# A causal attention kernel with experts: TensorE's work of one unit ordered by the shape of the array

### What does this kernel compute?

```python
xn = layernorm(x)                                   # x: (4, 512, 128)
kv = (xn @ w_kv_down) @ w_kv_up                     # (128,128), (128, 2048)
k, v = split(kv); q = xn @ w_q                      # 16 heads of 64
att = softmax(where(causal, q @ k.T * 64**-0.5, -inf))
attn = (att @ v) @ w_out                            # (1024, 128)
xhat = layernorm(xn); top1 = argmax(xn @ Wg.T)      # 8 experts
ffn = sum over e of (top1 == e) * (gelu((xhat*s_e + b_e) @ w1_e + b1_e) @ w2_e + b2_e)
out = x + attn + ffn
```

### What does the change do?

Within a unit TensorE now has three stretches: first all that contracts 64 rows (first maxima round, first score tile, second round, the other score tiles, third round), then what puts out 64 columns (denominators, product with the values), then the 128 by 128 work (turning the maxima, projections of queries, keys and values). The second and third score groups wait for other banks than before; the maxima rounds use four banks apart from the scores', the denominators go to `by` (shared with the first round and the projected queries), the product with the values to `bl`, the projected values to `bv`. ScalarE and VectorE follow that order. The second normalisation, of rows already normalised once, takes its variance from the first one's figures and is four multiplications by a scale on POOL; VectorE's second statistics are gone. The choice of the experts moves from the start to the last units. In the prologue queries, keys and values of unit 0 are projected ahead of the loop, as before, into other banks.

```diff
-        bl, bm = st[1][1], st[0][1]
+        bl, bv = st[1][1], st[0][1]
...
-        ROUNDS_X = (((bd, be), ((0, 3),)), ((bd, be), ((0, 2), (384, 0))), ((st[0][0], st[1][0]), ((0, 1),)))
+        ROUNDS_X = (((by, bd), ((0, 3),)), ((be, bq), ((0, 2), (384, 0))), ((bd, be), ((0, 1),)))
...
+            def normal_rows(b):
+                t = slice(b * TT, (b + 1) * TT)
+                nc.gpsimd.tensor_tensor(xhat[:, t, :], xn[:, t, :],
+                                        nrm2[:, 2, t].unsqueeze(2).to_broadcast([P, TT, C]), ALU.mult).then_inc(g_xhat, 1)
             for k in range(HEAD):
                 step(k, k)
+                if k == 0:
+                    variance_of_rows()
+                if k == 2:
+                    newton_of_rows()
+                if k >= 2:
+                    normal_rows(k - 2)
...
-                nc.scalar.activation(QH[i][:], bq[:], ACT.Copy).then_inc(a_q, 1)
...
-                nc.scalar.activation(rden[:], bl[:], ACT.Ln).then_inc(a_r, 1)
+                nc.scalar.activation(rden[:], by[:], ACT.Ln).then_inc(a_r, 1)
...
-            def step(u, k, first=False, prev=True, more=True, far=True):
+            def step(u, k, prev=True, more=True, far=True):
                 i = k % 2
-                if not first:
-                    exps(u, i)
-                if more:
-                    values(u + 1, (k + 1) % ROUND)
-                if far:
-                    high_queries_of(u + 2, i)
+                exps(u, i)
                 if prev:
                     reciprocal(u - 1)
                 if more:
                     max_rows(u + 1)
                 if far:
-                    high_keys_of(u + 2, i, bq)
+                    high_queries_of(u + 2, i)
+                    high_keys_of(u + 2, i)
+                if more:
+                    values(u + 1, (k + 1) % ROUND)
...
-                last.then_inc(v_x, 1)
+                    last.then_inc(v_x, 1)
...
                     maxima(u + 1, 2)
-                if far:
-                    low_queries_of(u + 2, i)
                 if norm:
                     invert(u - 1)
                     invert_more(u - 1)
                     kp = (k - 1) % ROUND
                     normalise(u - 1, 2 * (r if k else r - 1) + kp % 2, kp // 2)
                 if far:
-                    low_keys_of(u + 2, i, bq)
+                    low_queries_of(u + 2, i)
+                    low_keys_of(u + 2, i)
...
             for k in range(HEAD):
                 step(k, k, 0, norm=k > 0)
                 if k == 0:
                     dve.wait_ge(a_fold, 6)
                     low_queries(w_later[:, :, 0, :], w_later[:, :, 1, :], 2, PAIRS)
-                    ordered(statistics(xn, range(8, 12)))
-                if k == 1:
-                    ordered(statistics(xn, range(12, 16)))
-                    aggregate(range(NT))
-                    variance()
-                if k == 3:
-                    newton(1)
-                    normal(xhat, xn, range(0, 4)).then_inc(v_xhat, 1)
-                if k == 4:
-                    normal(xhat, xn, range(4, 10)).then_inc(v_xhat, 1)
-                if k == 5:
-                    normal(xhat, xn, range(10, 16)).then_inc(v_xhat, 1)
...
+                if k == ROUND - 2:
+                    choose()
...
-            def scores(u, i):
-                pe.wait_ge(a_m, u + 1)
-                pe.wait_ge(v_q, u + 1)
-                pe.wait_ge(v_k, u + 1)
-                for g, (bank_n, parts, _, _) in enumerate(GROUPS):
-                    if g == 1 and (not isinstance(u, int) or u > 1):
-                        pe.wait_ge(v_r, u - 1)
-                    if g == 2:
-                        pe.wait_ge(a_e, 6 * u + 2)
...
+            def score_tile(i, j, bank_n, c0, signal):
+                w = T - P * j
+                k = slice(j * P, (j + 1) * P)
+                for n, (left, right) in enumerate(((KH[i], QH[i]), (KH[i], QL[i]), (KL[i], QH[i]), (minus, mrow))):
+                    kk = slice(0, P) if left is minus else k
+                    for h in range(2):
+                        last = mm(st[h][bank_n][:, c0:c0 + w], left[HALF[h], kk], right[HALF[h], T - w:T],
+                                  start=n == 0, stop=n == 3)
+                        if n == 3 and signal:
+                            last.then_inc(s_st, 1)
...
-                    last = mm(bm[0:DH + 1, j * P:(j + 1) * P], mx[:, j, :], ident_r[:], start=True, stop=True)
+                    last = mm(be[0:DH + 1, j * P:(j + 1) * P], mx[:, j, :], ident_r[:], start=True, stop=True)
...
-                    last = mm(by[h * DH:(h + 1) * DH, P * j:T], VS[s][:, j, i * P + h * DH:i * P + (h + 1) * DH],
+                    last = mm(bl[h * DH:(h + 1) * DH, P * j:T], VS[s][:, j, i * P + h * DH:i * P + (h + 1) * DH],
...
+                    last = mm(bl[h * DH:(h + 1) * DH, P * j:T], VS[s][:, j, i * P + h * DH:i * P + (h + 1) * DH],
                               PR[i][h][:, c0:c0 + w], start=j == 0, stop=j == TT - 1)
                 if j == TT - 1:
                     last.then_inc(s_y, 1)
...
-            def step(u, k, r, first=False, prev=True, more=True, far=True):
+            def step(u, k, r, prev=True, more=True, far=True):
                 i = k % 2
                 kn, kf, kp = (k + 1) % ROUND, (k + 2) % ROUND, (k - 1) % ROUND
                 rn = r if k < ROUND - 1 else r + 1
                 rf = r if k < ROUND - 2 else r + 1
-                if not first:
-                    scores(u, i)
-                if first:
-                    project_v(kn)
-                    columns()
-                    logits()
-                    pe.wait_ge(v_fold, 5)
                 if more:
-                    pe.wait_ge(a_q, u + 2)
                     pe.wait_ge(a_k, u + 2)
+                    pe.wait_ge(v_q, u + 2)
                     max_round(1 - i, 0)
-                if more and not first:
-                    if kn == 0:
-                        pe.wait_ge(d_wv, 16 * rn)
-                    if prev and not (isinstance(u, int) and u < 2):
-                        pe.wait_ge(v_n, u - 1)
-                    project_v(kn)
+                pe.wait_ge(a_m, u + 1)
+                pe.wait_ge(v_k, u + 1)
+                if prev:
+                    pe.wait_ge(a_e, 6 * u)
+                score_tile(i, 0, 0, 0, True)
+                if more:
+                    pe.wait_ge(v_k, u + 2)
+                    max_round(1 - i, 1)
+                pe.wait_ge(a_v, u + 1)
+                if not isinstance(u, int) or u > 1:
+                    pe.wait_ge(v_n, u - 1)
+                score_tile(i, 1, 1, 0, False)
+                score_tile(i, 3, 1, 384, True)
+                pe.wait_ge(a_e, 6 * u + 2)
+                score_tile(i, 2, 0, 0, True)
+                if more:
+                    pe.wait_ge(v_x, 6 * (u + 1) + 3)
+                    max_round(1 - i, 2)
+                if prev:
+                    pe.wait_ge(g_s, 2 * u)
+                    if not more:
+                        pe.wait_ge(v_r, u - 1)
+                    denominators(1 - i)
+                    pe.wait_ge(a_e, 6 * u + 4)
+                    for j in range(TT):
+                        pv(kp, j)
+                if more:
+                    pe.wait_ge(v_x, 6 * (u + 1) + 6)
+                    turn_max()
                 if far:
                     if kf == 0:
                         pe.wait_ge(d_wqk, 16 * rf)
-                    if not first:
-                        pe.wait_ge(v_k, u + 2)
-                    pe.wait_ge(v_q, u + 2)
+                    if prev:
+                        pe.wait_ge(v_r, u)
                     project_q(kf)
+                    project_k(kf)
                 if more:
-                    pe.wait_ge(v_x, 3 * (u + 1) + 1)
-                    max_round(1 - i, 1)
-                    if first:
-                        pe.wait_ge(v_logit, 1)
-                        pe.wait_ge(v_xl, B)
-                    else:
-                        pe.wait_ge(a_e, 6 * (u + 1))
-                    max_round(1 - i, 2)
-                if prev:
-                    pe.wait_ge(a_e, 6 * u + 4)
-                    pe.wait_ge(g_s, 2 * u)
-                    if more:
-                        pe.wait_ge(a_v, u + 2)
-                    else:
-                        pe.wait_ge(v_n, u - 1)
-                    denominators(1 - i)
-                    for j in range(TT):
-                        pv(kp, j)
-                if more:
-                    pe.wait_ge(v_x, 3 * (u + 1) + 3)
-                    turn_max()
-                if far:
-                    pe.wait_ge(v_q, u + 3)
-                    project_k(kf, bq)
+                    if kn == 0:
+                        pe.wait_ge(d_wv, 16 * rn)
+                    pe.wait_ge(a_e, 6 * u + 3)
+                    project_v(kn)
```

(130 more changed lines are left out.)

4 lines of the change are left out of this document (2 added, 2 removed).

### What does the profiler show before the change?

The page is one execution under the profiler, slowest core; times in us unless marked ns, Lnnn a source line. Parts: engine busy times, 40 slices in busy tenths (PEclk is TensorE's granted clock), DMA queues, the critical chain, the costliest instruction groups (busy, mean ns, idle before and its releaser), DMA issues.

```text
span 407.0 us, 8594 instructions
## 1 busy us (share of the span) xinstructions
PE 382.1 (94%) x2828; PEld 259.3 (64%) x2828; DVE 293.8 (72%) x848; ACT 246.2 (60%) x467; POOL 219.8 (54%) x358
## 2 busy tenths in 40 slices
PE   0988799999999999999999999999999998999996
PEld 0576566666666666666666666666666665644774
DVE  4866597988777777777777777777777776486874
ACT  1724466666666666666666666666666665784771
POOL 4010565666666666666666666666666666641431
PEclk9976899999999999999999999999999999999999
DMA  8200000001000000020000000210000000300001
GB/s 238 54 0 2 0 2 4 0 2 53 27 2 2 2 2 2 0 79 0 0 0 0 0 0 0 92 37 0 0 0 0 0 0 1 99 6 2 24 28 52
DMA packets 11290, 8.23 MB, mean 20 GB/s; under 512 B 1506, under 2 KB 9860, under 8 KB 11268
## 3 DMA queue, kind: packets, MB, share of 16 engines
q1 hardware_dynamic: 11124, 7.88, 6.3%
q10 hardware_dynamic: 144, 0.07, 0.1%
HBM read 4.54 MB, written 1.05 MB: 14 GB/s over the span
## 4 chain that ended last, share of the span: by engine, by line
PE 72%; DVE 13%; issue 7%; ACT 5%; DMA 2%; SPq 0%; DVEq 0%; ACTq 0%
PE by L812 16%; PE st L788 16%; PE bd L798 6%; PE bq L757 6%; ACT PR L405 5%; PE st L820 5%; DVE be L586 5%; DVE bd L586 3%; PE st L941 3%; PE st L804 3%; PE st L819 3%; PE st L947 2%; PE st L942 2%; DVE mx L586 2%; DMA yT<-in_L_attn_w_kv_up_dram 2%
## 5 line engine op out<-in xcount | busy, mean ns | idle before, releaser
L309 POOL TENSOR_SCALAR_AFFINE_SELECT PR<-PR 128x256 f32<-128x256 f32 x128 | 49.4, 410 | 120.1 <-ACT PR L405 120.1
L586 DVE CUSTOM_DVE_ANT_0 bd<-bd,neg_qk 128x512 f32<-128x512 f32 (+2 forms) x96 | 48.5, 533 | 73.9 <-PE be L798 50.5
L405 ACT ACTIVATE PR<-st 128x512 f32<-128x512 f32 (+1 forms) x192 | 87.2, 530 | 21.0 <-PE st L788 20.7
L812 PE MATMUL by<-PR,VS 128*64 128x256 f32 (+3 forms) x512 | 74.6, 432 | 0.0
L313 POOL TENSOR_TENSOR PS<-PR 128x384 f32<-128x384 f32 x64 | 64.2, 1003 | 5.3
L812 PEld LDWEIGHTS by<-PR,VS 128*64 128x64 f32 x512 | 38.4, 137 | 44.1 <-issue 39.9
L586 DVE CUSTOM_DVE_ANT_0 be<-be,neg_qk 128x512 f32<-128x512 f32 (+2 forms) x96 | 50.5, 554 | 0.0
L788 PE MATMUL st<-QH,KH 64*128 64x512 f32 (+3 forms) x256 | 47.4, 367 | 3.0 <-ACT mrow L399 0.7
L319 POOL TENSOR_TENSOR PS<-PS,PR 128x256 f32<-128x256 f32 x64 | 47.3, 739 | 5.0
L399 ACT ACTIVATE mrow<-st 65x512 fp32r<-65x512 f32 x32 | 19.0, 594 | 44.2 <-PE st L804 44.2
L788 PE MATMUL st<-QL,KH 64*128 64x512 f32 (+3 forms) x256 | 42.3, 327 | 0.0
(11 more groups left out here) (233 smaller groups left out, 804.6 us busy)
## 6 DMA issues: line engine op xcount, KB each, us to landing
w_qk<-w_later SPq DMA_DIRECT2D x3, 512.0 KB, 3.1
yT<-in_L_attn_x_dram SPq DMA_DIRECT2D x4, 256.0 KB, 4.0
yT<-in_L_attn_w_kv_up_dram SPq DMA_DIRECT2D x4, 256.0 KB, 7.3
w_v<-w_later SPq DMA_DIRECT2D x3, 256.0 KB, 2.5
yT<-in_L_attn_w_q_dram SPq DMA_DIRECT2D x1, 512.0 KB, 7.6
w_later<-in_L_attn_w_out_dram SPq DMA_DIRECT2D x1, 512.0 KB
PR<-in_L_attn_x_dram SPq DMA_DIRECT2D x2, 256.0 KB, 3.1
VS<-in_L_attn_x_dram SPq DMA_DIRECT2D x2, 256.0 KB, 4.1
```

The source lines that it names most:

```text
L309: nc.gpsimd.affine_select(out=blocks, in_=blocks, compare_op=ALU.is_ge, fill=0.0, base=0, pattern=[[0, 2], [1, P]], channel_multiplier=-1) ...
L405: nc.scalar.activation(PR[i][h][:, c0:c0 + w], st[h][bank_n][:, 0:w], ACT.Exp).then_inc(a_e, 1)
L586: last = nc.vector.tensor_tensor_reduce(out=src[:, c0:c0 + w], in0=src[:, c0:c0 + w], in1=neg_qk[:, 512 - w:512], scale=1.0, scalar=-3.0e3 ...
L812: last = mm(by[h * DH:(h + 1) * DH, P * j:T], VS[s][:, j, i * P + h * DH:i * P + (h + 1) * DH], PR[i][h][:, c0:c0 + w], start=j == 0, stop ...
```

### What were the times without the change?

| | |
|---|---|
| median of the runs | 409.22 us |
| the profiled execution | 408.77 us |
| its span | 407.0 us |
| busy PE, DVE, ACT, POOL | 382.1, 293.8, 246.2, 219.8 us |
| shares of the chain that ended last | PE 72%, DVE 13%, issue 7%, ACT 5%, DMA 2% |
| granted TensorE clock, mean | 0.979 |
| one exponential, 128x512 or 128x256 (ACT) | 530 ns |
| copy of the maxima row (ACT) | 594 ns |
| copy of projected queries, keys or values (ACT) | 0.60 us |
| reciprocal of the denominators, first of two steps (ACT) | 597 ns |
| one bank's maximum over 128x512 (DVE) | 0.70 to 0.73 us |
| low part of queries or keys (DVE) | 0.69 us |
| inversion of the denominators, first step (DVE) | 0.68 us |

### What was predicted before the run?

The prediction took TensorE to bound the kernel. 409.2 us less 16 (0.5 in each of 31 units) and less 1 for VectorE's statistics gave 392 us, range 386 to 401 at 8 in 10.

### Did it help?

Run time went down by 6.3%.

The kernel after takes 383.73 us, the median of 4 runs (382.05 to 384.64), against 408.93 us before; the ratio is 0.9373 with a 95% interval of 0.9338 to 0.9409. The profiled execution took 384.27 us.

The account below looks back on a forecast made before the run.

Parts of the forecast that it names:

- TensorE bounds the kernel, and three waits can be filled: In the units TensorE sets the pace; moved work removes weight-load waits of 0.48 and 0.37 us and shrinks the 0.23.
- Which I put at 0.1 each: Cost in us of each change of array shape in TensorE's unit; five before the change, three after it.
- 8.95 us of matmuls: TensorE's matmul work in one steady 9.92 us unit, at the spacing the profile rows show; the change removes none.
- the lower bound of 9.25: Steady unit without the new head wait: 8.95 us of matmul work plus 0.3 for three changes of shape.
- A new wait at the unit's head, 0.15 us: TensorE waits at the head for copied projected queries and keys and VectorE's low queries, making the unit 9.40 us.
- The serial loop over three engines: Slower case: one shared bank makes the loop head wait, 0.4 us more per unit, 421 us; chance of slower 0.08.
- 0.5 us in each of 31 units: Gain per unit of the loop from the new TensorE order, 16 us in all.
- the same chain: The end after the units keeps its chain; the choice of experts moved there hides behind matmuls.
- Perhaps 1 us: Further gain in units 1 to 6 from the second statistics leaving VectorE.
- the 16 of the sum: The 16 us taken off 409.2 us for the gain of 0.5 us in each of 31 units.
- The dip of the clock stays: The 0.72 clock, placed in units 1 to 6, remains because the work ahead of it is hardly changed.

### Why was the prediction right in direction and too small in size?

**The main cause.** TensorE sets the pace of the 32 units, and the time fell because its order now has three changes of array shape in a unit instead of five and puts other work of the same shape over the wait for the exponentials. A unit fell from 9.92 to 9.26 us, 0.65 from start to start. With the new order and the old normalisation the kernel is 16.9 us faster than before; the other 8.7 us of the 25.6 come only when VectorE is also freed of the second normalisation. One pair of shape changes is worth some 0.35 to 0.43 us a unit. A small 128 by 128 matmul put into the middle of the 64-row stretch made the kernel take 395.5 us, the same matmul inside the 128 by 128 stretch 384.3 us, on the same chip; in the unit it cost 0.46 us, of which 0.11 is its own work. Where the pair stood before, the projection of the values lost 0.20 us and the scores lost 0.23. The cover for the exponentials is worth 0.24 us: with the second maxima round taken from between the score tiles the stretch up to the denominators grew by that. What little else the unit gained, 0.09 us, and the 0.11 of its new wait nearly cancel.

**"TensorE bounds the kernel, and three waits can be filled": right about the bound, wrong about what the waits were worth.** The weight loads had stood 0.48 us for the maxima, 0.37 for the copied maxima row and 0.23 for the exponentials; none of the three is left after the change. TensorE's share of the chain of waits rose from 72% to 88%. But the prediction took 0.47 us a unit for waits and 0.2 for two changes of shape. Of the waits only that for the exponentials was worth its length, 0.24 us. Ahead of the second maxima round the chain has 0.04 us of idle time, and ahead of the scores none. The weight load of the small matmul added to the 64-row stretch stands idle for 0.36 us with no other engine to wait for. So most of the 0.48 and the 0.37 lay under the change of shape and was no loss of its own.

**"Which I put at 0.1 each", of the changes of shape: half of what they cost.** No run had shown that figure. It measures about 0.2 (0.35 to 0.43 for a pair between 64 rows and 128 by 128; 0.35 for a pair between 64 rows and 64 columns, with the third maxima round moved, 393.3 us). I had counted 8.95 us of matmuls "at the spacing that the rows show", and that spacing must already have held part of that cost: the projection of the values took 0.91 us behind the first maxima round and takes 0.71 behind other projections. So the lower bound of 9.25 was no bound, and that the unit came out at 9.26 with a wait still in it is luck. The Trainium skill, "TensorEngine Tiling (Array Packing)", section Key Properties, says that changing the tiling mode, and not just the tile, drains TensorE; these runs agree.

**"A new wait at the unit's head, 0.15 us": right.** It is 0.11 us in the chain, for the copied keys. A matmul that costs 0.11 us, added ahead of it, left the unit at 9.27 us and took the wait out of the chain, which shows that it is a true wait. (The kernel's times, 384.3 against 383.7 us, are too coarse for that.) It runs from the end of the query projection: two copies of 0.60 us one behind the other and their hops, against 1.40 us of projections. The serial loop over three engines that would have made the kernel slower did not close, but not by much: VectorE's low queries end at 201.14 us, ScalarE's copy of the keys at 201.11, and the next unit's first matmul starts at 201.29.

**"0.5 us in each of 31 units": mis-sized.** Twenty-three steady units gave 0.65 each, 15.0 us. The unit next to the last, counted at 0.5 and followed by "the same chain", gave 2.5: without projections to hide them, the old order waited 0.76 us for maxima and 0.68 for the maxima row there, and the new one waits for neither.

**"Perhaps 1 us" for the statistics that leave VectorE: the step that failed.** I priced the part in the order of the kernel before, and there it is worth nothing that can be measured: put alone into that kernel it gave a ratio of 0.9989 (0.9967 to 1.0011). In the new order it is worth about 8.7 us: with the old normalisation put back on VectorE the kernel took 392.1 us. Rows of VectorE at its first maximum of a unit, before and after, show why:

```profile
199.50 0.70 DVE L586 CUSTOM_DVE_ANT_0 bd<-bd,neg_qk 128x512 f32<-128x512 f32 x1 [1.77 <-PE be L798]
```

```profile
211.25 0.70 DVE L620 CUSTOM_DVE_ANT_0 by<-by,neg_qk 128x512 f32<-128x512 f32 x1 [0.15 <-PE bd L810]
```

In the old order VectorE stands idle for 1.77 us before its first maximum, and in the new one for 0.15. The new order asks for three of the maxima back about 2.5 us after VectorE starts on them (201.98, and 204.45 for the third round). So 0.9 to 2.4 us of other work in front of them stops TensorE for up to 1.8 us, and after two of the five stops its clock fell too. The stops add up to 6.6 us and the slow stretches behind them to 3.4. The kernel with the new order and the old normalisation is 16.9 us faster than before (0.0414 of 409), close to the 16 of the sum, though by other terms, which is luck: it stands 0.65 us behind the kernel before at the start of unit 7, and then gains the 15.0 and the 2.5. The two parts of the change do not add: 16.9 and about 0.4 alone (at most 1.3 by its interval), 25.6 together.

**"The dip of the clock stays": half right.** The 0.72 is the mean from 24 to 55 us, which is the start and the first two units; I had read it for units 1 to 6, but from 50 to 85 us the clock was already 1.00. From 24 to 55 us it rose from 0.72 to 0.80. In the old order TensorE stood 2.3 and 2.5 us for maxima at 32 and 44 us and ran at 0.66 from 45 to 50 us; in the new one the longest such wait there is 1.1 us, and the clock is full from 40 us on. From 30 to 35 us it is at 0.50 in both, the lower level of 1.2 GHz.

### What carries over to other kernels?

When TensorE is the bottleneck and its matmuls use parts of the array, count the changes of shape in its order and look for each at the time of the first matmul behind it against the same matmul inside a run of its own shape; here each cost about 0.2 us, nearly as much as the wait for the exponentials, and the profile names no wait for it. The idle time of a weight load is no price by itself: part of it can lie under such a change, so take what the chain of waits shows. When an order is made tighter, price what sits on the other engines in the new order: work that was free behind a slack engine stands in the way when the slack is gone, and taking it away can be worth a third of the gain though alone it gives nothing. Before adding waits up, ask what covers them in the last iteration, where the filler work is missing.

### What did the runs show of the hardware that was not expected?

- A change of shape costs about the same in either kind tried: 0.35 us for the pair 64 rows, 128 by 128, 64 rows, with the added matmul's own 0.11 taken off; 0.35 us for the pair from 64 rows to 64 columns and back.
- An added matmul of 128 columns took 0.06 us where it stood and made the matmuls behind it take 0.05 more, so its price is 0.11 us.
- With the old normalisation in the new order, a stop of 1.8 us in TensorE was followed by a stretch at a granted clock of 0.66, in which the product with the values took 3.45 us instead of 2.15. Of the five stops in that kernel those of 1.45 and 1.81 us were followed by a slower clock, those of 1.60, 0.88 and 0.82 were not. So a stop can cost more than it lasts, but need not, and no run here shows what decides it.
